# Order of the last attention chunks, of GpSimd's small jobs and of the first layer's projections in an eight-core transformer kernel

### Which function is being tuned?

```python
x = layernorm(x + attn(x, wq, wk, wv, wo))       # 16 heads of 64, rope, full softmax over 2048 keys
for l in range(2):                               # inside: y = x
    h = shift_token(y)
    q, k, v = split(h @ wqkv[l], 3)              # 8 heads of 64
    q, k = rotary_xpos(l2norm(q) * qs[l], l2norm(k) * ks[l])
    y = y + local_attention(q, k, v) @ wo[l]     # windows of 512 tokens, this one and the one before
    h = layernorm(shift_token(y)) * lg[l] + lb[l]
    a, g = split(h @ w1[l] + b1[l], 2)
    y = y + (a * gelu(g)) @ w2[l] + b2[l]
x = layernorm(x + y)
```

### Which lines change?

Four parts. (1) Three chunks of pair 6 instead of two come before pair 7; the K and Q jobs of pair 7 are spread over 42 steps with at most 3 matmuls each (before 25 with at most 4), and the rest runs as 7.0, 7.1, 7.2, 6.3, 7.3. (2) On GpSimd the bias sums and the rounding of a tile move ahead of the step's other jobs; the sum of the next tile of a buffer comes 6 steps after the rounding for tiles up to 6, as before 3 for later ones; the X transposes wait 6 steps for tiles up to 6 and 5 for later ones (before 6 up to tile 10, then 3). (3) The scaling of the first table moves from the start of `layer(0)` into chunk 7.0. (4) W jobs still queued at the start of `layer(0)` no longer stand ahead of its k, q and v jobs: one of these precedes each two W jobs.

```diff
@@ class Plan, step @@
-                self.push(kind, l, t, 0, now + (2 if t >= 12 and kind == "h" else 6 if kind == "X" and t < 11 else 3))
+                self.push(kind, l, t, 0, now + (2 if t >= 12 and kind == "h" else 6 if kind == "X" and t < 7 else 5 if kind == "X" else 3))
@@ attention @@
-        self.pairs([(6, 0), (6, 1)], 25, 4)
-        for p, j in ((7, 0), (7, 1), (6, 2), (7, 2), (6, 3), (7, 3)):
+        self.pairs([(6, 0), (6, 1), (6, 2)], 42, 3)
+        for p, j in ((7, 0), (7, 1), (7, 2), (6, 3), (7, 3)):
@@ layer @@
         self.wide = True
+        rows = [j for j in self.queue if j[1][0] == "W"]
+        self.queue = [j for j in self.queue if j[1][0] != "W"]
         self.window_jobs(l, 0)
+
+        for i, j in enumerate(rows):
+            self.queue.insert(min(i + i // 2 + 1, len(self.queue)), j)
@@ gpsimd_program @@
+                    if kind == "g" and a == NP - 1 and b == 0 and i == 12:
+                        gpsimd_fold(e, 0, 0)
                     if kind == "l" and b == 0 and i == 0 and a < NW - 1 and (l, a + 1) not in folded:
                         folded.append((l, a + 1))
                         gpsimd_fold(e, l, a + 1)
+                for t in added.pop(now, []):
+                    e.wait_ge(D_xr[t % 4], 16 * (t // 4 + 1))
+                    e.tensor_tensor(m.XR[t % 4], m.XR[t % 4], m.BO, ALU.add).then_inc(s.P_xr, xr.up())
+                for what, stage, t in st.ex:
+                    if what == "L2" and stage == 0:
+                        e.wait_ge(s.V_ln, ln_index(0, t) + 1)
+                        if t >= 2:
+                            job_done(e, "X", 0, t - 2, 0)
+                        e.tensor_copy(m.XB[t % 2], m.XR[t % 4]).then_inc(s.P_xb, xb.up())
+                        if t + 4 < NT:
+                            added.setdefault(now + (6 if t < 7 else 3), []).append(t + 4)
                 for g in st.done:
                     kind, l, a, b = JOBS[g]
...
-                for what, stage, t in st.ex:
-                    if what == "L2" and stage == 0:
-                        e.wait_ge(s.V_ln, ln_index(0, t) + 1)
-                        if t >= 2:
-                            job_done(e, "X", 0, t - 2, 0)
-                        e.tensor_copy(m.XB[t % 2], m.XR[t % 4]).then_inc(s.P_xb, xb.up())
-                        if t + 4 < NT:
-                            added.setdefault(now + 3, []).append(t + 4)
-                for t in added.pop(now, []):
-                    e.wait_ge(D_xr[t % 4], 16 * (t // 4 + 1))
-                    e.tensor_tensor(m.XR[t % 4], m.XR[t % 4], m.BO, ALU.add).then_inc(s.P_xr, xr.up())
@@ gpsimd_layer @@
-            gpsimd_fold(e, l, 0)
+            if l == 1:
+                gpsimd_fold(e, 1, 0)
```

### What does the profiler show before the change?

The page is one execution under the profiler, slowest core; times in us unless marked ns, Lnnn a source line. Parts: engine busy times, 40 slices in busy tenths (PEclk is TensorE's granted clock), DMA queues, the critical chain, the costliest instruction groups (busy, mean ns, idle before and its releaser), DMA issues.

```text
span 2398.6 us, 33731 instructions; the slowest of 8 cores (2385.3 to 2398.6 us)
## 1 busy us (share of the span) xinstructions
PE 2111.0 (88%) x10384; PEld 858.7 (36%) x10384; DVE 1165.9 (49%) x1791; ACT 1111.7 (46%) x1308; POOL 667.9 (28%) x550
## 2 busy tenths in 40 slices
PE   5899899889889778776899999997777689999998
PEld 2322222222223233333344444443333344444443
DVE  4565665556646567776522221115677642222355
ACT  1288778888766426666211211224666531211100
POOL 3232333334424366221020002216432001000353
PEclk9899999999989889998999999999999899999999
DMA  8100002300012231224273212423022437221243
GB/s 212 40 1 10 10 1 45 62 10 1 27 44 106 79 118 41 97 86 125 99 131 61 36 27 78 142 97 115 14 84 91 136 110 127 38 45 18 101 172 123
DMA packets 51642, 177.70 MB, mean 74 GB/s; under 512 B 6672, under 2 KB 7056, under 8 KB 49040
## 3 DMA queue, kind: packets, MB, share of 16 engines
q1 hardware_dynamic: 36352, 124.15, 14.5%
q0 software_dynamic: 15120, 51.39, 12.4%
HBM read 184.95 MB, written 41.95 MB: 95 GB/s over the span
## 4 chain that ended last, share of the span: by engine, by line
PE 69%; DVE 13%; issue 9%; ACT 4%; DMA 3%; POOL 2%; DVEq 1%; ACTq 0%; POOLq 0%; SPq 0%
PE PS L1190 25%; PE PS L1205 13%; PE PS L1074 7%; PE PS L1016 5%; PE PS L1119 4%; PE PS L1158 3%; PE PS L1109 2%; PE PS L1154 2%; PE PS L1130 2%; DMA ARENA<-x 2%; PE PS L1086 2%; DVE ARENA L1259 1%; PE PS L1164 1%; ACT ARENA L1470 1%; DVE ARENA L1375 1%
## 5 line engine op out<-in xcount | busy, mean ns | idle before, releaser
L1470 ACT ACTIVATE ARENA<-PS,gbias 128x1024 bf16<-128x1024 f32 x512 | 552.0, 1115 | 135.8 <-PE PS L1017 131.2
L1190 PE MATMUL PS<-ARENA 128*128 128x512 bf16 x2816 | 613.6, 381 | 0.0
L1190 PEld LDWEIGHTS PS<-ARENA 128*128 128x128 bf16 x2816 | 276.3, 98 | 333.5 <-issue 5.3
L1294 DVE SCALAR_TENSOR_TENSOR ARENA<-PS,b_s,ARENA 128x512 bf16<-128x512 f32 x176 | 132.1, 751 | 456.7 <-ACT ARENA L1539 455.4
L1539 ACT ACTIVATE ARENA<-PS,b_s 128x512 f32<-128x512 f32 x176 | 120.8, 687 | 464.1 <-PE PS L1190 464.0
L1074 PE MATMUL PS<-ARENA 128*128 128x512 bf16 x1024 | 313.4, 394 | 10.8 <-ACT ARENA L1470 9.9
L1205 PE MATMUL PS<-ARENA 128*128 128x512 bf16 x1408 | 306.5, 379 | 4.2 <-DVE ARENA L1294 4.2
L1016 PE MATMUL PS<-ARENA 64*128 64x512 bf16 x512 | 202.3, 396 | 31.3 <-ACT ARENA L1470 28.9
L1017 PE MATMUL PS<-ARENA 64*128 64x512 bf16 x512 | 203.5, 398 | 0.0
L1205 PEld LDWEIGHTS PS<-ARENA 128*128 128x128 bf16 x1408 | 137.0, 98 | 167.6 <-issue 5.2
L915 POOL DMA_DIRECT2D ARENA<-l_w x36 | 19.0, 528 | 603.2 <-PE PS L1190 603.2
(11 more groups left out here) (120 smaller groups left out, 2575.8 us busy)
## 6 DMA issues: line engine op xcount, KB each, us to landing
ARENA<-spill_x SPq DMA_DIRECT2D x80, 512.0 KB, 4.1
spill_x<-ARENA SPq DMA_DIRECT2D x64, 512.0 KB, 2.7
ARENA<-l_w POOLq DMA_DIRECT2D x44, 512.0 KB, 5.1
ARENA<-x SPq DMA_DIRECT2D x32, 512.0 KB, 5.3
ARENA<-l_w POOLq DMA_DIRECT2D x44, 256.0 KB, 7.7
ARENA<-xpos SPq DMA_DIRECT2D x8, 1024.0 KB, 7.3
ARENA<-spill_x SPq DMA_DIRECT2D x32, 256.0 KB, 2.8
out<-ARENA SPq DMA_DIRECT2D x16, 512.0 KB, 2.7
```

Source lines behind the costliest of these rows:

```text
L1190: k = e.matmul(bank(2 * p + ag), m.W1[cc % 4][:, c * 256 + ag * 128:c * 256 + ag * 128 + 128], m.XW[b][:, c, :], start=c == 0, stop=c == 7)
L1294: e.scalar_tensor_tensor(m.H2[b][cc], bank(2 * mlp_pair(i)[0]), b1c[:, cc:cc + 1], m.GL[j % 3], ALU.add, ALU.mult).then_inc(s.V_h2, 1)
L1470: e.activation(exps(u), bank(2 * (u % 2), 2), AF.Exp, bias=gbias[a % 2][:, b:b + 1], scale=GSCALE).then_inc(s.S_exp, 1)
```

### How fast was the old version?

| what | value |
|---|---|
| median of 3 runs | 2401.31 us (2397.94 to 2415.35) |
| the profiled execution: own time, span of its slowest core | 2400.16 us, 2398.6 us |
| TensorE (PE) busy in the span | 2111.0 us, 88% |
| VectorE (DVE), ScalarE (ACT), GpSimd (POOL) busy | 1165.9, 1111.7, 667.9 us |
| chain that ended last, by engine | PE 69%, DVE 13%, issue 9%, ACT 4%, DMA 3%, POOL 2% |

### Faster or slower?

The edit saved 0.64% of the run time.

The changed kernel takes 2384.57 us (median of 9 runs) against 2400.39 us before (median of 9 runs). The ratio is 0.9936, with a 95% interval of 0.9918 to 0.9953, so the gain is 15.4 us (2400.39 x 0.0064). The profiled execution took 2387.12 us, its slowest core (core 3) spans 2385.6 us. One later run, that with the scaling put back, is read from cores 0 to 3 alone, because cores 4 to 7 ran in it at a lower clock.

What follows compares the result with a forecast made beforehand. With TensorE's matmuls unchanged, only its idle time from the last attention chunks to the layer's first window could be won: 6 + 7 + 3 = 16 us, likeliest 2385 us, range 2370 to 2400 us.

Steps and rivals of the forecast that it cites:

- The hole: Last attention chunks: TensorE waits 8.45 us for a GpSimd division behind a bias sum; rounding first, sum later saves 6 us.
- the new chunk order gives little by itself: Attention's end: about 54 W matmuls move behind it, so it ends about 11 us earlier and the tail grows as much.
- The second hole: After the attention, TensorE busy 9.68 of 20 us: table scaling and a tile wait leave the chain, 7 us saved.
- The way to slower: After the attention: three more tiles on busy VectorE cost 18 us against 11 us saved; slower by over 1%: 0.06.
- The turns: After the attention: W jobs taking turns with k, q and v jobs fill the second hole, 3 us more saved.
- the sum of 16 us: From the last attention chunks to the layer's first window: 6 us first hole, 7 us second hole, 3 us turns.

### Why the time was right and its reasons partly wrong

**The main cause.** The new chunk order takes 23 us out of the last eight chunks of the attention, and the turns and the early scaling take back enough of the longer tail behind it (the stretch from the close of the last chunk to the first local product with the values) that 15.4 us are left. With the new order alone, the transposes' waits included, the eight chunks took 188.0 us instead of 211.6 us, as short as with all four parts (188.4 us). Three chunks of pair 7 now close one behind the other, so W jobs queue up, and TensorE has work while GpSimd is late with a division. On core 3 of the kernel before it waited 9.9 us for the division of chunk 7.2; in the changed kernel it does not wait for that one.

The order is needed for the gain and is not all of it. Alone it leaves a ratio of 0.9971 (interval 0.9946 to 0.9996), and the whole change without the turns 0.9970 (0.9958 to 0.9981). With the old chunk order put back in the changed kernel nothing was left of the gain (1.0014, interval 1.0003 to 1.0024), but not all of that is the order's own worth: GpSimd's new order alone shortened the cores' mean span by 8.3 us (2392.2 to 2384.0 us), and with transposes' waits, early scaling and turns added to it, still under the old chunk order, the span was 2392.4 us.

**Where the attention's 23.2 us are** (means of eight cores): 11.1 us are idle time of TensorE that is gone (31.9 to 20.8 us). The other 12.1 us are busy time. 32 W matmuls were moved behind the attention (on core 3, 192 of the 256 ran before the last close, now 160), 6.9 us at the 0.216 us that one takes there (3.45 us for 16), and 16 transposes with them (80 before, now 64), about 0.9 us at 0.45 us for eight. The rest, some 4 us, goes with the granted clock, which rose from 0.94 to 1.00 in the second half of the stretch; that it is the clock's is argued, not shown.

**The hole: a step that is right by itself and worth nothing here.** The prediction gave 6 us to GpSimd's new order, with the rounding first and the bias sums three steps later. That order alone did take 5.9 us off the hole (9.9 to 4.0 us on core 3). But put back to the old one in the changed kernel it cost nothing: attention 188.3 us, ratio 0.9934 against 0.9936. GpSimd then stood 6.05 us for a load ahead of the division, as before, and TensorE worked on. The hole needs a late division and an empty queue; GpSimd's order cures part of the one, the chunk order cures the other, and with it there is nothing left for the first to save.

**The step that failed** is "the new chunk order gives little by itself". It treated the new order as a shift of work that saves in the attention what it adds to the tail, 54 matmuls and 11 us each way. Measured were 32 matmuls, 23.6 us saved in the attention and 17.5 us added to the tail, with the order alone. So the order saved 6.1 us more than it cost, before any other part helped. What the estimate missed is that a queue with work in it hides another engine's delay.

**The second hole: part of it.** Behind the attention TensorE stood half idle, and for the table scaling moved off the path and an earlier load the prediction counted 7 us. The scaling put back made the tail 4.4 us longer on the four cores that can be compared (82.6 and 78.2 us). GpSimd's order, from which the earlier load was to come, is worth 0.8 us in the tail of the changed kernel (79.3 and 78.5 us), though alone it took 3.7 us off the tail of the kernel before (70.6 to 66.9 us). So some 5 us were there. The largest wait of that tail, 14.9 us of transposes for GpSimd's rounding on core 3, is gone in the changed kernel; with the new chunk order alone it is 0.3 us, so that order ends this wait too, where GpSimd's order alone halves it (7.1 us). The turns were put at 3 us and are worth 5.7 us in the tail (84.2 us without them).

**The way to slower happened.** The tail was to grow by 18 us for more tiles behind the attention; with the chunk order alone it grew by 17.5 us, and turns, scaling and GpSimd's order together took 9.6 us of that back (88.1 to 78.5 us). That it was VectorE's time, as that case had it, is not shown: VectorE was busy 11.5 us longer in the tail on core 3 (47.1 to 58.5 us), but no run took that work away. It did not make the kernel slower, because the attention saved twice what that case had allowed. That the sum of 16 us met the 15.4 us is therefore partly chance: a gain given to the wrong part stood in for one that was left out.

**What ends the tail.** With the three other parts but the old chunk order, the attention was 8.0 us shorter than before and the kernel no faster: TensorE came to window 1's k and q jobs before their table and waited 10.39 us on core 3. That load is issued only when the last W tile is normalized and its store issued. It stands on core 3's chain of waits with 7.47 us in the kernel before and with 7.13 us in the changed kernel, and TensorE's idle time in the tail is what it was (21.6 and 21.5 us on core 3).

What stays open: the chunk order, the spread of pair 7's projections over 42 steps and the transposes' new waits were not tried one by one; which part made the kernel longer under the old chunk order is not known; and an earlier load of window 1's table was not tried.

### What carries over to other kernels?

Before crediting a fix of the engine that is late, see whether the engine that waits has other work: a backlog of ready jobs hid a delay of over 8 us here, and with it there the fix was worth nothing in that stretch, though alone it shortened the kernel. Judge parts that may cure the same wait by putting each one back in the changed kernel as well as by running each alone; the two gave opposite verdicts on GpSimd's order. And when putting one part back loses the whole gain, see whether the parts that are left do harm without it, before the whole gain is put down to that one. And when work is moved behind a stage, look for what ends the next one: here a table load behind the last tile.

### What did the hardware show beside this?

VectorE's normalization of a tile (line 1354, in and out of SBUF) takes 0.81 us when GpSimd stands still and over twice that when a two-input operation of GpSimd's (TENSOR_TENSOR) starts ahead of it or within 0.1 us of it. The timeline of the changed kernel on core 3, two tiles of VectorE and then GpSimd's work during the second:

```profile
854.43 0.81 DVE L1354 TENSOR_SCALAR ARENA<-ARENA,rstd,nmr 128x1024 f32<-128x1024 f32 x1
...
864.41 1.71 DVE L1354 TENSOR_SCALAR ARENA<-ARENA,rstd,nmr 128x1024 f32<-128x1024 f32 x1
...
864.30 1.27 POOL L883 TENSOR_TENSOR ARENA<-ARENA 128x512 f32<-128x512 f32 x1
865.53 1.72 POOL L881 TENSOR_TENSOR ARENA<-ARENA 128x512 f32<-128x512 f32 x1
```

GpSimd was idle from 850.27 to 855.44 us and busy from 862.89 to 869.64 us. Where VectorE starts 0.2 us ahead, it is GpSimd that pays, 1.75 us for a half of a division that takes 1.26 us elsewhere:

```profile
741.10 0.81 DVE L1354 TENSOR_SCALAR ARENA<-ARENA,rstd,nmr 128x1024 f32<-128x1024 f32 x1
741.30 1.75 POOL L912 TENSOR_TENSOR ARENA<-ARENA 64x512 bf16<-64x512 f32 x1 [0.33 <-POOL ARENA L905]
```

The Trainium skill, "GPSIMD Engine Reference", section 1 Specifications, says that GpSimd's SBUF interfaces are shared with VectorE, with contention for VectorE's instructions in a 2-port perf mode or with two SBUF inputs; these rows agree that the two engines slow each other, 1.71 against 0.81 us, though no run took GpSimd's work away there and no row shows the mode. The tile of the 1.71 us is the last one, ahead of the table load that ends the tail.

The hole cost more than its length: after TensorE's 9.87 us of idle time on core 3 of the kernel before, three W matmuls took 1.44 us, against 0.82 us in a steady step. The granted clock (the number behind GpSimd's count) was 0.57 in the 4.38 us behind the wait and 1.00, the higher of its two levels, in the 9 us that follow:

```profile
786.62 1.44 PE L1130 MATMUL PS<-ARENA 128*128 128x512 bf16 x3 [9.87 <-POOL ARENA L894]
```

```profile
786.62:791.00 4.38, 4.38 (x12) 1.19 (x12) 0.00 (x0) 1.11 (x1) 1.04 (x1) 0.57 0.35 116
791.00:800.00 9.00, 8.97 (x49) 3.38 (x49) 3.64 (x7) 6.50 (x8) 2.35 (x1) 1.00 0.01 3
```
